# Adjacency masks as bytes in two-chunk slots, with the row shift added as an 8-bit code

**Profiler page.** How to read it: one execution, slowest core, us unless ns; L and a number is a source line. 1 busy time by engine, 2 the same in 40 slices (tenths; PEclk the granted TensorE clock), 3 DMA queues, 4 the chain that set the end, 5 groups by cost and what they waited for, 6 DMA issues and landing times. The chain is left out here.

```text
span 385.5 us, 5795 instructions
## 1 busy us (share of the span) xinstructions
PE 345.7 (90%) x2375; PEld 125.6 (33%) x2375; DVE 301.8 (78%) x331; ACT 193.1 (50%) x265; POOL 116.9 (30%) x160
## 2 busy tenths in 40 slices
PE   1598896999867989998998999989999999999996
PEld 0355331223211222332322323322224233335564
DVE  2826969998889999999899788899997999622211
ACT  1122635776466569635657765346567565412100
POOL 4870841111111124145211611102017697001400
PEclk9989899999999999999999999999999999999999
DMA  6999999999696976746899679999999960000011
GB/s 212 258 214 212 215 214 213 214 213 214 127 148 116 156 135 131 127 92 111 123 145 158 99 133 103 108 86 96 108 103 106 103 65 0 2 0 2 2 54 56
DMA packets 15849, 47.93 MB, mean 124 GB/s; under 512 B 1552, under 2 KB 1616, under 8 KB 15568
## 3 DMA queue, kind: packets, MB, share of 16 engines
q0 software_dynamic: 14656, 44.05, 73.8%
q1 hardware_dynamic: 1168, 3.52, 2.5%
HBM read 111.53 MB, written 1.05 MB: 292 GB/s over the span
## 5 line engine op out<-in xcount | busy, mean ns | idle before, releaser
L670 ACT ACTIVATE yp<-yp,tbias 128x1024 f32<-128x1024 f32 (+1 forms) x160 | 150.9, 975 | 101.4 <-DVE yp L897 100.4
L897 DVE SCALAR_TENSOR_TENSOR yp<-s8b,t8neg,am 128x1024 f32<-128x1024 f32 (+1 forms) x160 | 164.6, 1079 | 6.9 <-PE pb L1224 5.8
L1203 PE MATMUL pb<-yp,enta 128*64 128x512 f32 x512 | 136.2, 616 | 21.8 <-ACT yp L670 21.7
L809 DVE TENSOR_TENSOR am<-am,vx 128x4096 uint16<-128x4096 uint16 x32 | 73.7, 2304 | 1.6 <-ACT vx L564 1.2
L436 POOL DMA_DIRECT2D am<-adj_t x64 | 34.8, 562 | 123.4 <-DVE yp L897 123.1
L1224 PE MATMUL pb<-yp,onesf 128*32 128x512 f32 x512 | 68.2, 605 | 0.0
L1203 PEld LDWEIGHTS pb<-yp,enta 128*64 128x64 f32 x512 | 28.4, 136 | 87.1 <-ACT yp L670 53.6
L1115 PE MATMUL pb<-am,h 128*64 128x512 bf16 (+1 forms) x432 | 55.1, 379 | 0.0
L1115 PEld LDWEIGHTS pb<-am,h 128*64 128x64 bf16 x432 | 26.3, 110 | 39.5 <-issue 28.7
L445 POOL DMA_DIRECT2D am<-adj_t x16 | 11.4, 715 | 60.5 <-DVE yp L897 60.5
L1115 PE MATMUL pa<-am,h 128*64 128x512 fp8e4 x240 | 28.2, 380 | 0.0
(11 more groups left out here) (160 smaller groups left out, 245.7 us busy)
## 6 DMA issues: line engine op xcount, KB each, us to landing
am<-adj_t POOLq DMA_DIRECT2D x80, 512.0 KB, 11.6
edge<-adj_t POOLq DMA_DIRECT2D x4, 512.0 KB, 9.9
enta<-ent SPq DMA_DIRECT2D x1, 1040.0 KB, 5.1
xs<-xt SPq DMA_DIRECT2D x1, 1024.0 KB, 11.5
out<-yp SPq DMA_DIRECT2D x4, 256.0 KB, 2.0
mats<-eye SPq DMA_DIRECT2D x1, 320.0 KB, 7.0
wt_sb<-w_t SPq DMA_DIRECT2D x1, 32.0 KB, 2.1
a_sb<-a_cols SPq DMA_DIRECT2D x1, 0.5 KB, 2.0
```

The costliest lines, as they stand in the source:

```text
L670: e = sc.activation(y, y, ACT.Exp, bias=tbias[:, at:at + 1])
L809: v.tensor_tensor(at, at, vx[:, pair(b) % 2, cols(b)].bitcast(U16).unsqueeze(1).to_broadcast([P, 2 * tiles(b), width(b)]), ALU.bitwise_xor ...
L897: y = v.scalar_tensor_tensor(out=yp[:, n % YS, r * HALF:r * HALF + W], in0=s8b[:, pair(b) % 2, cols(b)], scalar=t8neg[:, at:at + 1], in1=a ...
L1203: t.matmul(acc2(b)[s * D:(s + 1) * D, :], enta[:, at, 0:D], yp[:, n % YS, s * HALF:(s + 1) * HALF], start=(jt == 0), stop=final, tile_posi ...
```

**Old kernel.**

| | before |
|---|---|
| median of 3 runs | 390.28 us (387.43 to 391.92) |
| span of the profiled execution | 385.5 us |
| TensorE busy | 345.7 us (90%) |
| VectorE busy | 301.8 us (78%) |
| ScalarE busy | 193.1 us (50%) |
| GpSimd busy | 116.9 us (30%) |
| transfers | 47.93 MB, mean 124 GB/s |
| read from HBM | 111.53 MB |

**Reference program.**

```python
def gnn0(item, ent, adj, W, a):              # attention
    scores = ((item @ W) @ a[:64, 0])[:, None] + ((ent @ W) @ a[64:, 0])[None, :]
    e = where(scores > 0, scores, 0.2 * scores)
    e = where(adj > 0, e, -9e15)
    return elu(softmax(e, axis=1) @ ent + item)

def gnn1(x, adj):                            # sum over neighbours
    return (adj == 1).astype(x.dtype) @ x + x

h = maximum(layernorm(x), 0);  x = x + gnn0(h, ent, adj, W, a)
h = maximum(layernorm(x), 0);  x = x + gnn1(h, adj)
```

**Modification.** The masks are kept as 8-bit floats in 28 slots of two chunks each, so that all but the last eight chunks stay where they landed, and no chunk is fetched a second time; the last eight go to slots that come free. The shift of a row is an 8-bit code; `put_codes` views slot and codes as 16-bit pairs, adds them and writes the sum into one of two `coded` buffers, from which the step reads signed bytes. Scores are scaled by `1/delta`, and the exponential by `delta`; `delta` is worked out in the set-up from a bound on the scores. GpSimd keeps 11 transfers under way, and adds the identity to a piece in one instruction of four diagonals.

```diff
-RING = 24
+UNIT = 2 * CHUNK
+SLOTS = 28
...
+EDGE = 56
+CODE = 256 - EDGE - 48
+SPAN = 46.0
+NONE = 128.0
+STEP = 8.0
...
+UNDER_WAY = 11
...
+    def last_piece(U):
+        return max(v for v, (p, j) in enumerate(ORDER) if 2 * U in chunks_of(p, j) or 2 * U + 1 in chunks_of(p, j))
+    def free_at(U):
+        v = last_piece(U)
+        return max(steps_of(U), PIECE_AT[v] + SUB if v < PIECES else STEPS_ALL)
+    free_first = sorted(range(SLOTS), key=free_at)
+    slot_of = list(range(SLOTS)) + free_first[:NU - SLOTS]
+    def chunk_at(q):
+        return slot_of[q // 2], q % 2 * CHUNK
+    def landed_of(q):
+        return slot_of[q // 2] * 2 + q % 2, 16 * (1 + (q // 2 >= SLOTS))
...
     def landed_at(q):
-        n = min(24, max(0, int(q * 1.27 - 14.2))) if q < 32 else 0
-        return max(n, step_past(q - RING) + 5) if q >= RING else n
+        return min(24, max(0, int(q * 1.27 - 14.2))) if q < 32 else 2 * (q - 24) + 7
...
-        am = sb("am", [P, RING, CHUNK], BF16)
-        edge = sb("edge", [P, EDGES, 2 * CHUNK], FP8)
-        part = sb("part", [P, len(VISITS), HALF], F32)
+        am = sb("am", [P, SLOTS, UNIT], FP8)
+        coded = sb("coded", [P, 2, UNIT], U8)
...
-        vx = sb("vx", [P, 2, 2 * HALF], BF16)
+        vx = sb("vx", [P, 2, 2 * HALF], U8)
...
+        def diagonal(v):
+            p, j = ORDER[v]
+            slot, at = chunk_at(chunk0[j % 2] + j) if p == 0 else chunk_at(chunks_of(p, j)[0])
+            step = HALF + P if p == 0 else 2 * HALF + P
+            at += slot * UNIT + (j % 2 * HALF if p else 0)
+            return am_flat[:, at:at + SUB * step].rearrange("p (i k) -> p i k", k=step)[:, :, 0:P]
+        def part(k):
+            return h0[:, (0, 1, 0)[k]]
...
-                if q >= RING:
-                    pool.wait_ge(y_made, step_past(q - RING))
-                pool.dma_start(am[:, q % RING], adj_t[q]).then_inc(landed[q % RING], 16)
-            def load_edges(u):
-                v = LOADED[u]
-                if u >= RINGED:
-                    pool.wait_ge(y_made, step_past(ring_chunk(u)))
-                elif u >= EDGES:
-                    pool.wait_ge(piece_done, LOADED[u - EDGES] + 1)
-                q, r = chunks_of(*ORDER[v])
-                pool.dma_start(edges_flat(v), adj_t[q:r + 1:r - q].rearrange("c p n -> p c n")).then_inc(edges_in[v], 16)
-            g.iota(krow[:], [[1, KC]], base=0, channel_multiplier=0,
+                if q >= UNDER_WAY:
+                    k, n = landed_of(q - UNDER_WAY)
+                    pool.wait_ge(landed[k], n)
+                if q // 2 >= SLOTS:
+                    U = slot_of[q // 2]
+                    pool.wait_ge(coded_ready, U + 1)
+                    pool.wait_ge(piece_done, last_piece(U) + 1)
+                slot, at = chunk_at(q)
+                pool.dma_start(am[:, slot, at:at + CHUNK], adj_t[q]).then_inc(landed[landed_of(q)[0]], 16)
...
+            pool.wait_ge(wn_sb, 1)
+            link(g.tensor_tensor(wn[:], wn[:], half[:], ALU.pow))
+            g.tensor_scalar(wn[:], wn[:], 1.001 * D ** 0.5, 0.0, ALU.mult, ALU.add).then_inc(wn_ready, 1)
...
-                pool.wait_ge(edges_in[w], 16)
-                for i in range(SUB):
-                    e = edges(w)[:, i, j % 2, i * P:(i + 1) * P]
-                    g.tensor_tensor(e, e, eyeb[:], ALU.add, saturate=False).then_inc(own_ready, 1)
-            def edges_at(u):
-                return step_past(ring_chunk(u)) if u >= RINGED else LOAD_AT[u]
-            q, u = RING, 0
+                pool.wait_ge(coded_ready, chunks_of(p, j)[j % 2 if p == 0 else 0] // 2 + 1)
+                e = diagonal(w)
+                g.tensor_tensor(e, e, eyeb[:].unsqueeze(1).to_broadcast([P, SUB, P]), ALU.add,
+                                saturate=False).then_inc(own_ready, 1)
...
+            def load_step(q):
+                if q // 2 < SLOTS:
+                    return max(0, int((q - 24) * 1.4))
+                return free_at(slot_of[q // 2])
...
-                    sc.copy(s8b[:, p % 2, i * HALF:(i + 1) * HALF], bank_s(i)).then_inc(s8_ready, 1)
+                    sc.activation(s8b[:, p % 2, i * HALF:(i + 1) * HALF], bank_s(i), ACT.Copy,
+                                  scale=delta[:, 1:2]).then_inc(s8_ready, 1)
...
-                    e = sc.activation(y, y, ACT.Exp, bias=tbias[:, at:at + 1])
+                    at = jt * m + r
+                    e = sc.activation(y, y, ACT.Exp, bias=tbias[:, at:at + 1], scale=delta[:, 0:1])
...
+            dve.wait_ge(wn_ready, 1)
+            link(v.tensor_tensor(lim[:, 9:10], lim[:, 8:9], wn[:], ALU.add))
+            link(v.tensor_scalar(lim[:, 10:11], lim[:, 7:8], -ALPHA, lim[:, 9:10], ALU.mult, ALU.add))
+            link(v.tensor_scalar(lim[:, 10:11], lim[:, 10:11], 1.0 / SPAN, STEP, ALU.mult, ALU.max))
+            link(v.tensor_scalar(delta[:, 0:1].bitcast(I32), lim[:, 10:11].bitcast(I32), 0x7F800000, None,
+                                 ALU.bitwise_and))
+            link(v.tensor_scalar(delta[:, 0:1], delta[:, 0:1], 2.0, None, ALU.mult))
+            link(v.reciprocal(delta[:, 1:2], delta[:, 0:1]))
+            link(v.tensor_scalar(lim[:, 10:11], delta[:, 0:1], 48.0, lim[:, 9:10], ALU.mult, ALU.subtract))
+            link(v.tensor_scalar(lim[:, 11:12], lim[:, 9:10], delta[:, 1:2], CODE - NONE, ALU.mult, ALU.add))
+            link(v.tensor_scalar(lim[:, 8:9], delta[:, 1:2], -1.0, None, ALU.mult))
+            v.tensor_scalar(t8neg[:], tcol[:], ALPHA - 1.0, delta[:, 1:2], ALU.mult, ALU.mult)
+            v.tensor_scalar(tbias[:], tcol[:], lim[:, 10:11], None, ALU.add).then_inc(tb_ready, 1)
...
-                link(v.tensor_scalar(vb[:, 0, 0:s], vq[:, 2, 0:s], -1.0, lim[:, 9:10], ALU.mult, ALU.subtract))
-                link(v.scalar_tensor_tensor(out=vb[:, 1, 0:s], in0=vq[:, 3, 0:s], scalar=-8.0, in1=vb[:, 0, 0:s],
-                                            op0=ALU.add, op1=ALU.max))
+                link(v.tensor_scalar(vq[:, 1, 0:s], vq[:, 2, 0:s], lim[:, 8:9], lim[:, 11:12], ALU.mult, ALU.add))
+                link(v.scalar_tensor_tensor(out=vq[:, 0, 0:s], in0=um[:, 0:s], scalar=STEPS / 2.0, in1=vq[:, 1, 0:s],
+                                            op0=ALU.is_ge, op1=ALU.mult))
                 if b >= 1:
                     dve.wait_ge(vrow_ps, first[b])
-                v.tensor_tensor(vb[:, 2, 0:s].bitcast(U16), vb[:, 1, 0:s].bitcast(U16),
-                                unit[:, 0:s].bitcast(U16), ALU.bitwise_xor).then_inc(vb_ready, 1)
-            def put_shift(b, c):
-                q = chunk0[b] + c
-                if c == 0:
+                v.tensor_scalar(vb[:, 0:s], vq[:, 0, 0:s], NONE, None, ALU.add).then_inc(vb_ready, 1)
+            def put_codes(b, u):
+                U = unit_at(b, u)
+                if u == 0:
                     dve.wait_ge(vx_ready, first[b + 1])
-                for w in DIRECT:
-                    if q in chunks_of(*ORDER[w]):
-                        dve.wait_ge(piece_done, w + 1)
-                at = am[:, q % RING:q % RING + 2].bitcast(U16).rearrange("p c (t i) -> p (c t) i", t=tiles(b))
-                v.tensor_tensor(at, at, vx[:, pair(b) % 2, cols(b)].bitcast(U16).unsqueeze(1).to_broadcast(
-                    [P, 2 * tiles(b), width(b)]), ALU.bitwise_xor).then_inc(am_ready, 2)
+                t = 2 * tiles(b)
+                v.tensor_tensor(coded[:, U % 2].bitcast(U16).rearrange("p (t i) -> p t i", t=t),
+                                am[:, slot_of[U]].bitcast(U16).rearrange("p (t i) -> p t i", t=t),
+                                vx[:, pair(b) % 2, cols(b)].bitcast(U16).unsqueeze(1).to_broadcast(
+                                    [P, t, width(b) // 2]), ALU.add).then_inc(coded_ready, 1)
...
-                    e = jt % 2 * 2 * HALF + r * HALF
+                    at = jt * m + r
+                    e = jt % SUB * 2 * HALF + r * HALF
                     y = v.scalar_tensor_tensor(out=yp[:, n % YS, r * HALF:r * HALF + W], in0=s8b[:, pair(b) % 2, cols(b)],
-                                               scalar=t8neg[:, at:at + 1], in1=am[:, (chunk0[b] + c) % RING, e:e + W],
+                                               scalar=t8neg[:, at:at + 1], in1=coded[:, unit_at(b, c // 2) % 2, e:e + W].bitcast(I8),
                                                op0=ALU.max, op1=ALU.add)
...
-                    if v in DIRECT:
-                        for q in chunks_of(p, j):
-                            pe.wait_ge(landed[q % RING], 16 * (q // RING + 1))
-                    else:
-                        pe.wait_ge(edges_in[v], 16)
+                    for q in chunks_of(p, j):
+                        pe.wait_ge(landed[landed_of(q)[0]], landed_of(q)[1])
                     pe.wait_ge(h_ready, unit_of(j))
                     if v in OWN:
-                        pe.wait_ge(own_ready, (OWN.index(v) + 1) * SUB)
+                        pe.wait_ge(own_ready, OWN.index(v) + 1)
```

(136 more changed lines are left out.)

57 lines of the change are left out of this document (16 added, 41 removed).

**Predicted.** VectorE and TensorE share the limit, so the gain is bounded by TensorE's 21.7 us of waits for the exponentials. Terms: 6.5 + 4 - 1 = about 10 us, giving 380 us, range 371 to 389.

**Effect.** Run time went down by 1.6%.

The changed kernel takes 382.96 us (median of 4 runs, 382.31 to 383.49) and the kernel before, run beside it, 388.96 us: a ratio of 0.9842, with a 95% interval of 0.9806 to 0.9878. A second comparison gave 383.19 against 390.00 us, 0.9834 (0.9794 to 0.9874). So the change takes 6 to 7 us off.

The account below looks back on a forecast made before the run.

Parts of the forecast that it names:

- The main cause: Step loop: TensorE idles beside busy VectorE; mask updates fall from 2304 ns to about 1.15 us, relieving VectorE by 37 us.
- TensorE's 21.7 us of waits: Whole span: TensorE's waits for the exponentials bound the gain; 14.7 us lie between 40 and 160 us, 7.0 us later.
- little before 100 us: Steps up to 100 us: little gain counted, as transfers are saturated and chunks come no faster.
- 6.5 us from 100 to 150 us: Step loop between 100 and 150 us: 6 to 7 us saved, entered in the sum as 6.5.
- 4 us after that: After 150 us: about 4 us saved of TensorE's later 7.0 us of waits.
- 1 us lost in the set-up: Start of the kernel: about 1 us lost to later first chunks and the longer set-up chain.
- The transfers do run full up to 100 us: Chunk loading up to 100 us: transfers saturated at 213 GB/s, 2.46 us per 512 KB chunk.
- longer identity adds: Rival's slower case: three-quarters fewer but longer identity adds, with later chunks, cost a few us.
- The reloads: Transfers: the 20 reloads go, but TensorE waited for none of them.
- the fear that chunks come 4% later: Chunk loading: byte-sized reloads moved 102 GB/s, 2.57 us for half the bytes, so chunks come perhaps 4% later.
- The main rival: VectorE's mask update: 16-bit add at half the exclusive-or's rate, 2.3 us as before, total 393 us; chance of slower 0.08.

Follow-up runs that it names:

- the relief alone: Kernel before, exclusive-or on one chunk of every two, the other chunk's steps reading it again, an add replacing the reciprocal: 379.84 against 389.31 us, 0.9736.

**Why the prediction was right, and where its sum was not.**

The forecast was 380 us, 10 us less; measured were 6 to 7 us less, inside the range.

The main cause, right in the forecast: VectorE kept TensorE waiting in the step loop, and its mask update shrank from 2304 to 1217 ns, 32 times, because it works on half as many 16-bit elements. That relief alone, put into the kernel before, took it from 389.31 to 379.84 us, 9.5 us; with three quarters of each add done twice, which put VectorE's load back to 300.6 us (before: 301.8), the changed kernel took 393.66 us, more than the kernel before. That some 35 us of relief could be worth only about 10 us was read rightly from TensorE's 21.7 us of waits: TensorE is busy for 90% of the span, and its own work hardly changed.

The forecast was added up from stretches: little before 100 us, 6.5 us from 100 to 150 us, 4 us after that, and 1 us lost in the set-up. The total before that loss, 10.5 us, comes near the 9.5 us of the relief alone, but partly by luck, for the stretches differ. From the first product of step 0 in TensorE's order to the last product of the steps, the profiles took:

| stretch | forecast | before | the relief alone | changed kernel |
|---|---|---|---|---|
| steps 0 to 24 | little less | 55.0 us | 53.1 us | 53.7 us |
| steps 24 to 50 | 6.5 us less | 60.8 us | 57.7 us | 58.4 us |
| step 50 to the last product | 4 us less | 182.1 us | 177.4 us | 179.3 us |
| together | 10.5 us less | 297.9 us | 288.1 us | 291.4 us |

So the term that was mis-sized most is the middle one: about 2.5 us came there and not 6.5, and even the relief alone brought about 3. The 6.5 us fit a mean saving of 0.29 us in each of some 22 steps, but a step gets shorter only where TensorE waits in it, and most of its waits lie where a later block's sums are read and its shifts worked out. There VectorE stands still up to 3.4 us for TensorE's last sum, reads it for 2.5 us, and makes no scores meanwhile; a faster VectorE only gets there sooner and waits longer (12.9 instead of 8.1 us). With those sums two steps sooner in TensorE's order the changed kernel took 373.66 us, 9.5 us less, and TensorE's waits for the exponentials fell from 15.2 to 4.5 us. The same re-timing on the kernel before gave 3.5 us. So part of what the relief is worth stayed locked up in an order of work that had been laid out for the slower VectorE. The transfers do run full up to 100 us, as the forecast said (a share of 1.06), but they weren't the limit there: TensorE waited for none, and between 80 and 100 us it was busy all 20.00 us itself.

The changed kernel also brought costs with it, about 3 us against the relief alone (291.4 against 288.1 us in the steps). The forecast let the exponential stay as it was, without a reason. The change scales the codes, so the exponential gets its scale from a tile, and each takes 91 ns longer (1240 for 1149 ns, 805 for 714 ns). The Trainium skill says as much (ScalarE: Activation LUTs, "What ACT_TABLE_LOAD costs": each per-partition pointer operand adds about 93 ns), and the trace agrees. ScalarE has time to spare (busy 206.8 us of 381.6), yet this isn't hidden, for in the step loop it is an exponential that TensorE waits for. The price is 1 to 2 us: with a constant scale the changed kernel took 381.12 us instead of about 383, with a tile of ones the kernel before took 392.09 instead of 389.97 us, with an interval down to nothing, and where the sums were two steps sooner the constant was worth 1.0 us.

The second cost is a collision that the forecast half saw when it named longer identity adds as something that could cost a few us. The adds became cheaper in all (11.1 us for 35.0 us), but one of the eight now falls beside a small instruction of VectorE's shift, which takes 1.55 us instead of 0.29, and TensorE's wait at step 59 grows from 0.58 to 1.84 us. With the sums two steps sooner the two no longer meet, the instruction takes 0.29 us, and that wait is gone; no run moved the add alone. Of the 3 us, at most 1 us stays open, and so does part of the 4.35 us by which the changed kernel with its relief taken back was slower than the kernel before.

The 1 us for the set-up can't be settled: step 0 began at 45.0 us in one execution of the changed kernel, at 43.9 us in another, at 42.4 us in the kernel before and at 45.0 us in it with the relief alone, where the set-up is the same.

The reloads: right that TensorE never waited for them, and that their going would bring nothing; with VectorE's load put back, the changed kernel without any reloads was no faster than the kernel before. Wrong was the fear that chunks come 4% later: transfers of half the bytes ran at 107 instead of 213 GB/s with the same share of the engines, so a chunk takes 512 KB / 213 GB/s = 2.46 us before and 256 KB / 107 GB/s = 2.45 us after. The 4% had been read from reloads, which fetched two chunks at once.

The main rival that was named, a 16-bit add at half the rate of the exclusive-or, did not come: 1217 ns for 2048 elements, against 1232 ns for an exclusive-or of as many.

**What to carry to other kernels.**

Price a relief by the waits of the engine that is full, and then look where those waits lie: a relief that is spread over all steps saves time only in those where its engine is the one that ends the wait. After making an engine faster, go through the fixed order again, for places where it now arrives too early; here that was worth more than the change itself (9.5 against 6 to 7 us; 3.5 us on the kernel before). And look at every operand that a change turns from a constant into a tile, on the engines that look idle too.

**What the runs showed of the hardware.**

- Casting transfers take the same time for half the bytes written: 107 GB/s of 8-bit against 213 GB/s of 16-bit elements from the same int32 source, both at a share of 1.06.
- An identity add on GpSimd took 1.09 to 2.08 us for four diagonals in one instruction (mean 1.40), and 0.40 to 2.46 us for one diagonal before (means 1.11 and 1.17). In the kernel before, eight of one diagonal ran in 3.45 us late in the span, where VectorE has little to do, so the means tell more of what ran beside them than of the work. Eight instructions (11.1 us) replaced 32 (25.8 + 9.2 us).
- VectorE's scalar instruction on 8 elements per partition (L815) took 0.29 us, and 1.54 or 1.55 us in the seven profiles in which an identity add of GpSimd ended 0.04 us before it. In the two with the sums of all blocks two steps sooner it took 0.29 us every time.
- In the set-up, TensorE's granted clock over 20 to 40 us was 0.74 in one execution and 1.00 in another of the same kernel; with 36 more matmuls ahead of it, it was 0.91, and they brought no time.
